# Second cross-attention with top-54 scores: the mask and the row sum leave VectorE, and the residual is added one tile later

### Which function is being tuned?

```python
def _L1_xattn_ref(x, W_qkv, W_o, beta_q, beta_k, gate, log_tau, K_mem, V_mem, clip_k):
    D = x.shape[-1]
    ...
    Q = qkv[..., :D]
    alpha = jax.nn.sigmoid(gate)
    tau = jnp.exp(log_tau)
    coef = (alpha * beta_q + (1.0 - alpha) * beta_k) * scale * tau
    scores = coef * jnp.einsum('bsd,bnd->bsn', Q, K_mem)
    scores = scores - jnp.max(scores, axis=-1, keepdims=True)
    thr = jax.lax.top_k(scores, clip_k)[0][..., -1:]
    scores = jnp.where(scores < thr, -jnp.inf, scores)
    att = jax.nn.softmax(scores, axis=-1)
    out = jnp.einsum('bsn,bnd->bsd', att, V_mem)
    return out @ W_o.T
...
x = x + _L1_xattn_ref(_layernorm(x, axis=-1), L1_xattn_W_qkv, L1_xattn_W_o, ..., ctx_2048, ctx_2048, 54)
```

### What does the change do?

POOL masks the exponential in two instructions: a comparison of the scores with the 54th value into a new buffer `keep`, then a product. The values get a 257th column of ones, so that the product with the values also gives the sum. DVE takes the reciprocal of it from PSUM in round 5 of the next tile's search (`invert`), and adds the projection of a tile to x in round 1 of the search after that (`add`). The turned output goes to `QB` in place of `OB`.

```diff
-        vals = sb("vals", [P, 2, KTILES, D])
+        vals = sb("vals", [P, 2, KTILES, D + 1])
...
+            @block.gpsimd
+            def _(pool):
+                last = KEEP - 1 - 8 * (ROUNDS - 1)
+                pool.memset(vals[:, :, :, D:D + 1], 1.0).then_inc(ones_set, 1)
+                for i in range(TILES):
+                    t = i % CH
+                    pool.wait_ge(dstep, (i + 1) * (2 * ROUNDS - 1))
+                    if i:
+                        pool.wait_ge(masked, i)
+                    pool.tensor_scalar(keep[:, :], s_sb[:, t, :], top[:, t, ROUNDS - 1, last:last + 1], None,
+                                       ALU.is_ge).then_inc(kept, 1)
+                    pool.wait_ge(kept, i + 1)
+                    pool.wait_ge(expd, i + 1)
+                    pool.tensor_tensor(att[:, t, :], att[:, t, :], keep[:, :], ALU.mult).then_inc(masked, 1)
...
-                        mm = pe.matmul(OB[:, 0:D], attT[0:r, j, :], vals[0:r, s, j, :],
+                        mm = pe.matmul(OB[:, 0:D + 1], attT[0:r, j, :], vals[0:r, s, j, :],
...
-                            mm = pe.transpose(OB[:, D + k * P:D + (k + 1) * P], o_sb[:, k * P:(k + 1) * P], c["ident"][:, :])
+                            mm = pe.transpose(QB[:, k * P:(k + 1) * P], o_sb[:, k * P:(k + 1) * P], c["ident"][:, :])
...
-                        act.copy(oT[:, :], OB[:, D:2 * D]).then_inc(oT_copied, 1)
+                        act.copy(oT[:, :], QB[:, 0:D]).then_inc(oT_copied, 1)
...
+                        if r == 1 and i >= 2:
+                            add(i - 2)
+                        if r == 5 and i:
+                            invert(i - 1)
                         if r + 1 < ROUNDS:
                             step(r, dve.match_replace(work[:, :], top[:, t, r, :], left, -3.0e38))
+
+                def invert(i):
+                    dve.wait_ge(av_done, i + 1)
+                    dve.reciprocal(rtotal[:, i % 2:i % 2 + 1], OB[:, D:D + 1]).then_inc(rtotal_done, 1)
+
+                def add(i):
+                    dve.wait_ge(proj_done, i + 1)
+                    dve.tensor_tensor(x_sb[:, i, :], OB[:, 0:D], x_sb[:, i, :], ALU.add).then_inc(x_added, 1)
...
-                        last = KEEP - 1 - 8 * (ROUNDS - 1)
-                        dve.wait_ge(expd, i + 1)
-                        dve.scalar_tensor_tensor(out=att[:, t, :], in0=s_sb[:, t, :],
-                                                 scalar=top[:, t, ROUNDS - 1, last:last + 1], in1=att[:, t, :],
-                                                 op0=ALU.is_ge, op1=ALU.mult,
-                                                 accum_out=total[:, t:t + 1]).then_inc(masked, 1)
-                        dve.wait_ge(masked, i + 1)
-                        dve.reciprocal(rtotal[:, t:t + 1], total[:, t:t + 1]).then_inc(rtotal_done, 1)
                         if t + 1 < CH:
                             find_largest(b, t + 1)
                         elif more:
                             find_largest(b + 1, 0)
-                        dve.wait_ge(proj_done, i + 1)
-                        dve.tensor_tensor(x_sb[:, i, :], OB[:, 0:D], x_sb[:, i, :], ALU.add).then_inc(x_added, 1)
+                        else:
+                            add(i - 1)
+                            invert(i)
+                            add(i)
```

More of the change, by code:

```diff
@@ L2790, in load @@
             full = KEYS // P
-            sp.dma_start(vals[:, s, 0:full, :], ins["ctx"][b, 0:full * P, :].rearrange("(j p) d -> p j d", p=P)
+            sp.dma_start(vals[:, s, 0:full, 0:D], ins["ctx"][b, 0:full * P, :].rearrange("(j p) d -> p j d", p=P)
                          ).then_inc(ctx_loaded[s], 16)
-            sp.dma_start(vals[0:KEYS - full * P, s, full, :], ins["ctx"][b, full * P:KEYS, :]
+            sp.dma_start(vals[0:KEYS - full * P, s, full, 0:D], ins["ctx"][b, full * P:KEYS, :]
                          ).then_inc(ctx_loaded[s], 16)
@@ L2807, in xattn1 @@
         s_sb = sb("s_sb", [P, 2, KEYS])
-        work = sb("work", [P, KEYS])
+        work, keep = sb("work", [P, KEYS]), sb("keep", [P, KEYS])
         att = sb("att", [P, 2, KEYS])
@@ L2811, in xattn1 @@
         top = sb("top", [P, 2, ROUNDS, 8])
-        negmax, total, rtotal = sb("negmax", [P, 2]), sb("total", [P, 2]), sb("rtotal", [P, 2])
+        negmax, rtotal = sb("negmax", [P, 2]), sb("rtotal", [P, 2])
         o_sb, oT = sb("o_sb", [P, D]), sb("oT", [P, D])
@@ L2816, in xattn1 @@
         QB, OB = ps("QB", [P, 512]), ps("OB", [P, 512])
-        coef_step, coef_act = sem("coef_step"), sem("coef_act")
+        coef_step, coef_act, ones_set, kept = sem("coef_step"), sem("coef_act"), sem("ones_set"), sem("kept")
         q_done, q_ready, scored, s_copied = sem("q_done"), sem("q_ready"), sem("scored"), sem("s_copied")
@@ L2884, in _ @@
                 pe.wait_ge(loaded, 96)
+                pe.wait_ge(ones_set, 1)
                 queries(0, 0)
```

### Where does the old version spend its time?

One profiled execution on the slowest core, in us unless ns is written; L12 is line 12 of the kernel. 1 busy time (PEld: TensorE's weight loads), 2 busy tenths in 40 slices (PEclk: granted clock), 3 DMA queues, 4 the chain that ended last, 5 costly groups with the idle time before them and its releaser, 6 DMA issues. The chain is left out here.

```text
span 4464.1 us, 78710 instructions
## 1 busy us (share of the span) xinstructions
PE 3717.4 (83%) x30590; PEld 2361.6 (53%) x30590; DVE 2981.2 (67%) x5212; ACT 1912.4 (43%) x3750; POOL 1316.7 (29%) x1289
## 2 busy tenths in 40 slices
PE   6999999929999999999969999997757996666574
PEld 4544444417778778777734444444533453444452
DVE  4799999965555555555457766766327885999632
ACT  3655555514444444444425555555213453222221
POOL 2344444445555555555410000000233000000023
PEclk8999999969999999999979999997778897888777
DMA  3555555544444444444253443431225332111123
GB/s 104 187 185 180 180 180 180 163 151 133 127 131 127 126 128 126 124 128 127 71 148 99 105 109 90 111 91 57 72 79 178 92 88 65 59 59 59 57 77 92
DMA packets 504191, 518.44 MB, mean 116 GB/s; under 512 B 291272, under 2 KB 419792, under 8 KB 484112
## 3 DMA queue, kind: packets, MB, share of 16 engines
q1 hardware_dynamic: 497008, 494.79, 35.9%
q0 software_dynamic: 6816, 18.62, 1.5%
HBM read 334.89 MB, written 178.01 MB: 115 GB/s over the span
## 5 line engine op out<-in xcount | busy, mean ns | idle before, releaser
L2283 ACT ACTIVATE xat_ex<-xat_SC 128x1024 f32<-128x1024 f32 (+1 forms) x416 | 426.1, 1024 | 392.3 <-PE xat_SC L2194 376.9
L1058 DVE SCALAR_TENSOR_TENSOR gdn_f_cv<-gdn_f_PJ,gdn_f_cw,gdn_f_cv 128x510 f32<-128x510 f32 (+2 forms) x768 | 523.9, 737 | 62.0 <-ACT gdn_f_cv L1010 61.9
L946 PE MATMUL gdn_f_PJ<-gdn_f_wq,gdn_xnT 128*64 128x256 f32 x4096 | 486.6, 385 | 48.7 <-DVE gdn_f_cv L1058 35.3
L946 PEld LDWEIGHTS gdn_f_PJ<-gdn_f_wq,gdn_xnT 128*64 128x64 f32 x4096 | 278.3, 137 | 302.4 <-DVE gdn_f_cv L1058 102.5
L2343 DVE TENSOR_SCALAR xat_ex<-xat_ex,xat_high 128x1024 f32<-128x1024 f32 (+1 forms) x416 | 308.2, 750 | 156.0 <-ACT xat_ex L2283 153.9
L1010 ACT ACTIVATE gdn_f_cv<-gdn_f_PJ,gdn_f_cw 128x512 f32<-128x512 f32 x256 | 175.7, 686 | 324.0 <-PE gdn_f_PJ L946 324.0
L2215 PE MATMUL xat_PV<-xat_ex,xat_vv 128*17 128x256 f32 (+1 forms) x3328 | 278.5, 409 | 26.7 <-DVE xat_ex L2343 26.6
L2194 PE MATMUL xat_SC<-xat_qst,xat_kst 96*128 96x256 bf16 (+1 forms) x1664 | 269.5, 287 | 31.1 <-DMA xat_kst<-xat_k_parts 30.9
L2194 PEld LDWEIGHTS xat_SC<-xat_qst,xat_kst 96*128 96x128 bf16 (+1 forms) x1664 | 149.8, 102 | 200.1 <-issue 129.6
L957 PE MATMUL gdn_f_ZB<-gdn_f_wz,gdn_xnT 128*128 128x512 f32 x512 | 253.9, 618 | 0.0
L1485 PE MATMUL gdn_m_bank<-gdn_m_wo,gdn_m_ogT 128*128 128x256 f32 x1024 | 252.1, 390 | 0.7 <-ACT gdn_m_ogT L1592 0.7
(11 more groups left out here) (373 smaller groups left out, 8318.5 us busy)
## 6 DMA issues: line engine op xcount, KB each, us to landing
gdn_kqv_d<-gdn_f_kqv SPq DMA_DIRECT2D x64, 1024.0 KB, 7.2
gdn_m_kqv<-gdn_kqv_d SPq DMA_DIRECT2D x64, 1024.0 KB, 5.2
xat_kst<-xat_k_parts SPq DMA_DIRECT2D x144, 256.0 KB, 5.0
gdn_sz_d<-gdn_f_sz SPq DMA_DIRECT2D x64, 512.0 KB, 3.6
gdn_m_gcb<-gdn_gc_rows SPq DMA_DIRECT2D x128, 256.0 KB, 4.2
gdn_m_sz<-gdn_sz_d SPq DMA_DIRECT2D x64, 512.0 KB, 3.5
xat_k_parts<-xat_parts SPq DMA_DIRECT2D x24, 768.0 KB, 3.6
gdn_f_wq<-in_gdn_wq SPq DMA_DIRECT2D x8, 1536.0 KB, 7.4
```

Source lines behind the costliest of these rows:

```text
L946: mm = pe.matmul(PJ[q % NPJ][64 * m:64 * m + 64, k, :], xnT[:, kt, t0:t0 + 64], wq[:, g % 2, kt, which, m * T:(m + 1) * T], start=(kt == 0 ...
L1058: ins_ = dve.scalar_tensor_tensor(out=cv[:, q % NPJ, :, s:T], in0=PJ[q % NPJ][:, :, 0:T - s], scalar=cw[:, g, e, j:j + 1], in1=cv[:, q % N ...
L2283: act.activation(ex[0:r, g % NE_, :, :], SC[g % 2][0:r, :, :], ACT.Exp, scale=0.25).then_inc(exped, 1)
```

### How fast was the old version?

| what | value |
|---|---|
| median time | 4460.29 us |
| time of the profiled execution | 4465.82 us, its span 4464.1 us |
| whole span: PE, DVE, ACT, POOL busy | 83%, 67%, 43%, 29% |
| 4000 to 4050 us: PE, DVE, ACT, POOL busy of 50 us | 34.61, 49.09, 12.05, 0.00 |
| starts of the searches of two successive tiles | 3897.07 and 3924.05 us |
| DVE mask and sum, L3015, 128x1601 | x16, mean 1878 ns, and 82 ns to read the sum |
| DVE reciprocal, L3020 | x16, mean 164 ns |
| DVE `max` L3000 and `match_replace` L3005, 128x1601 | mean 1828 and 1812 ns |
| POOL product of two tensors, L1174, 128x1024, another stage | x16, mean 2363 ns |
| ACT exponential, L2953, 128x1601 | x16, mean 1642 ns |

### What happened to the run time?

Slower: a run takes 2.1% more time than it did.

The changed kernel takes 4555.23 us (median of five runs, 4549.88 to 4562.45) against 4460.29 us: a ratio of 1.0212, with a 95% interval of 1.02 to 1.0224. It is 95 us slower.

What follows compares the result with a forecast made beforehand. It took a loop through all engines, longer than DVE's work, as the bound: 437 us for 378, first interval saving 2, end 4 more, so +61, 4521; most of some 25 for PE's slow rate gives 4542 us, range 4508 to 4568.

Steps and rivals of the forecast that it cites:

- the main cause: Reciprocal in round 5 of the next search: the search after can't start before 29.8 us, or 32.6 with queries.
- what the clock costs: PE, idle about 5 us ahead of the turned output, runs slower: about 2 us more a tile, some 25 in all.
- the end of the stage: After the last search, two POOL instructions (3.7 us, and 2 to 4) replace 2 us of DVE: 4 us more.
- What DVE gives up: On DVE, 1.88 + 0.08 us of masking goes; its own work falls to about 25.1 us a tile.
- scores that are ready in time: Other side, next tile's scores not late: tile 25.1 us, kernel about 4435; faster by over 0.2% given 3%.
- POOL is off the path: Products with the values don't wait on POOL: masked 5.4 us into the next search, done by 16, before round 5.
- The loop without the clock: Loop through all engines, closing 14 times, seven of each kind: 437 us, where 14 tiles took 378.

### Why was the prediction right?

The forecast was 4542 us in a range of 4508 to 4568, 95% for slower; measured were 4555 us, 95 more than before. The direction and the main cause were right. Two terms of the sum were too small: what the clock costs, and the end of the stage.

**The main cause.** PE issues the scores of a tile behind the projection of the tile two before it. The change put the reciprocal that this projection needs into round 5 of the search between, 21 us after the start of that search. So each search can start only a full scaling, turning, projection, scoring and copying behind round 5 of the last: 33.5 us in the mean of 14 steps, where DVE's own work for a tile is some 25. With the reciprocal one round (3.8 us) earlier, and nothing else changed, the kernel took 4499.8 us, 55 less, and 14 x 3.8 is 53. With the scores and their copies issued ahead of the scaling, turning and projection, and all else as the change has it, it took 4445.5 us, and the searches were 25.6 us apart in place of 32.9. These two settle it. "PSUM — Partial Sum Buffer", section "Engine vs sequencer instructions", of the Trainium skill says that matmuls start and complete in program order; the trace agrees, as the scores began at 3912.13 us, directly behind the projection begun at 3910.26, though the queries they read had been ready since 3880.8.

**What DVE gives up.** The forecast said that masking takes 1.96 us from DVE in each tile and its own work falls to about 25.1 us. That was right, and hidden: once the loop was opened, a tile without queries took 25.05 us. In the changed kernel DVE is busy 36.00 of 50 us against 49.09 and waits for scores 126 us in all. For scores that are ready in time the forecast named 4435 us; with the loop opened it was 4445.5, as the seven searches behind queries still waited 1.2 to 2.0 us each, and the end of the stage is some 6 us longer.

**POOL is off the path.** It was said that the masked exponential is there 5.4 us into the next search and the products with the values are done by 16, ahead of round 5. Measured were 5.1 and 14.2 us in the search begun at 3919.28; in the other tiles but the last the products were done by 14.1 to 15.7 us, and by 17.6 in the first, always ahead of the reciprocal at 21. One more POOL product of 2.86 us in every tile left the time at 4554.0 us, so the longer masking is not what costs.

**The clock.** The forecast had PE idle for about 5 us ahead of the turned output, and put about 2 us a tile, 25 in all, on its coming back at the lower rate. The mechanism is borne out; the pause was longer, mostly 6.3 to 7.9 us, as the products with the values were done sooner. Behind a pause of 7.09 us the granted clock was 0.51 and the projection took 2.08 us, where before, behind a pause of 0.56 us, it took 1.13 at 1.00. With filling work on PE through that pause the kernel took 4532.4 us, 23 less. "TensorE: Matmul & The Clock Gate", section "What's actually happening", of the Trainium skill has the array at 1.2 GHz when idle and at 2.4 GHz when busy; this trace shows these two levels.

**The terms that were too small.** The loop without the clock was put at 31.2 us in the mean, and 21 us in all were added for the clock. Measured were 33.48 us, 2.3 more in each of 14 steps, or 32 us: 11 were missing. With the filling work, the steps in which the clock stayed up took 30.0 us without queries and 32.8 with them, 31.4 in the mean. By that the clock cost 2.1 us a step, 29 in all, and the forecast had taken 21 of it; the other 3 us are the loop itself, 0.2 us longer a step than forecast. At the end of the stage 4 us were forecast and 6.3 measured (46.55 against 40.25 us from the last search's start): the comparison on POOL, put at 2 to 4 us, took 4.33 and the product 3.56, in place of 1.96 of DVE. Together 13 us, the miss.

### What carries over to other kernels?

When a small result is taken later to fill an engine's queue, follow its readers through every in-order queue behind it: here the late reader itself (the scaling and the projection) cost nothing; the scores that PE had queued behind it did. An engine that was 98% busy (49.09 of 50 us) can become idle over a quarter of the time (36.00 of 50 us busy) by a delay of something off its own path. If a result is to come late, issue the next tile's independent work ahead of what waits for it; that one move turned 2.1% slower (4555.2 us) into 0.3% faster (4445.5 us).

### What did the runs show of the hardware that was not expected?

- On POOL the comparison with one tensor input was dearer than the product of two. Groups by line of after:

```profile
L2854 POOL TENSOR_SCALAR xat_keep<-xat_s_sb,xat_top 128x1601 f32<-128x1601 f32 x16 | 69.3, 4329 | 331.9 <-DVE xat_top L3016 331.9
L2858 POOL TENSOR_TENSOR xat_att<-xat_att,xat_keep 128x1601 f32<-128x1601 f32 x16 | 57.1, 3566 | 79.1 <-ACT xat_att L2969 79.0
```

  That is 2.70 against 2.23 ns for an element of a row, and a product of a tensor with itself took 2857 ns, 1.78. "GPSIMD Engine Reference", section 4.1 (Engine selection), of the Trainium skill has GPSIMD about 2x slower than VectorE for operations with two inputs, and roughly at line rate for those with one. The product agrees: it took 1.9 times the 1878 ns of VectorE's masking of the same size. The comparison, with a per-row threshold read from a tensor, took 2.3 times as long as that, and here the measurement decides.
- POOL's traffic did not slow `max` or `match_replace` by a measurable amount: 1829 and 1811 ns with it, 1828 and 1812 without.
- With the reciprocal one round earlier, a pause of 3.7 us left the turning at the full rate (0.44 us), and the clock fell just behind it (projection 1.84 us, granted clock 0.57 from 3892 to 3896 us). With filling work on PE in the pause, three of 15 projections still fell to the lower level behind pauses of 1.2 to 1.4 us, while others behind pauses of up to 1.8 us did not. Why those three, no run here tells.
